# The expert tile's products behind the products with V in each attention step

## The chip, the cores and the metric

One NeuronCore of a Trainium2 chip runs the whole program. The metric is the device time of one execution in microseconds (us), as the median of three runs. Matrix work is done by TensorE (PE in the rows; PEld is its weight load), elementwise work by VectorE (DVE) and ScalarE (ACT), indexed transfers are issued by GpSimd (POOL), plain transfers by SyncE (SP).

## The reference

For 16 images of 64 channels and 56 x 56 pixels, one block of a vision transformer is computed, cut here to what matters:

```
h = tok(x)                                  # 3x3 patches, three small layers, 3136 tokens of 64 channels
h = concat([cls, h])                        # 3137 tokens
a = layernorm(h)
h = h + softmax(a @ a.T / sqrt(64)) @ a     # every token against every token
t = layernorm(h)                            # all 16 images' tokens in one queue
e = argmax(softmax(t @ gate_w + gate_b))    # one of 8 experts, with a capacity
y = relu(t @ w1[e] + b1[e]) @ w2[e] + b2[e]
h = h + y * prob                            # 0 for tokens beyond the capacity
```

## The kernel before, in words

The program runs image by image. For image b an attention stage is followed by a mix stage, in which the rest of image b (context folded, residual, second norm, router) is interleaved with the token stage of image b + 1 (`mix`, L787 on). The experts' work of earlier images is laid into the attention stage: four groups of eight tiles of 128 tokens each.

An attention stage has 100 steps (`STEPS`), four units (`NU`) of 25 key tiles (`NT`); step g treats unit g // 25 and key tile g % 25. In step g:

- TensorE computes the scores S(g) (four matmuls, L697), after the exponentials of step g - 2 have left their bank (`s_exp`);
- ScalarE takes the exponentials (L982 with a row sum, and in the steps for which `twice(g)` holds also L979, the 16-bit high part);
- VectorE makes the high part by a cast (L1386) where ScalarE did not, and the low part el(g) by a subtraction (L1388); `s_el` tells TensorE of it;
- TensorE computes the products with V three steps later (`LAG`): V(k), k = g - 3, four matmuls at L734. They wait for el(k). The first of a unit (k = 25, 50, 75) also waits until ScalarE has copied the unit before out of its banks (`context_out`, L971, in steps 27, 52, 77 after that step's exponentials; it waits for the last V of the unit).

An expert group takes up steps from 17, 35, 53 or 71 (`TURN_STEPS`): in that step eight transposes of the group's records (`turn_records`, L650), from two steps later in every other step one tile's first layer (`hidden`, six matmuls at L662; ScalarE answers with two activations at L958 and `f_ma`), and two steps after each of them its second layer (`result`, four recorded matmuls at L674 and one at L676). So in most odd steps from 19 to 89 TensorE has a `result` and a `hidden`; together they are called E(g) here. After a group's last tile ScalarE copies its results (`result_out`, L964), and VectorE finishes the group in nine parts, one a step, from 19 steps after the turn (`finish_group`). VectorE also places the image before into the expert queue in steps 12 to 30 (`place_...`, not for image 0).

Each engine takes its own instructions in the order written in the program. In a step TensorE's order is: scores of step g; a late token or key turn in a few early steps; the experts' work; the next image's first convolutions at the end of the stage; products with V. `wait_ge` calls stand in that order too.

Of the kernel before, what the change touches and what calls it, by code (L numbers as in the profile page):

```python
# [45 lines left out]
def vit_block_kernel(nc, x, cls_tok, W1, b1, W2, b2, W3, b3, gate_w, gate_b, w1, fb1, w2, fb2, out):  # L46
# [3 lines left out]
    D = C  # L50
    TAPS = 9
    E, _, FF = w1.shape
    T = B * N
    CAP = max(1, -(-5 * T // (4 * E)))
# [56 lines left out]
    RLAG = 2  # L111
    TURN_STEPS = (17, 35, 53, 71)
    HIDDEN_STEPS = tuple(range(s + 2, s + 2 + 2 * GT, 2) for s in TURN_STEPS)
# [35 lines left out]
    with ExitStack() as ctx:  # L149
# [9 lines left out]
        def bank(k, n=512):  # L159
            return ps[:, 512 * k:512 * k + n]  # L160
# [5 lines left out]
        def halves(k):  # L166
            return (ps[:, 512 * (k + 1) - QA:512 * (k + 1)], 0, QA), (ps[:, 512 * (k + 1):512 * (k + 1) + QB], QA, QB)
# [204 lines left out]
        def settle(eng):  # L372

            eng.sem_inc(s_settled, 1)
# [189 lines left out]
        def _(pe):  # L564
# [4 lines left out]
            def conv(t, c):  # L569

                if c >= 1:
                    pe.wait_ge(s_h1, t * NCP + c)
                for kt, (which, r, q) in enumerate(WINDOW):
                    for a in range(2):
                        r0 = r + CROWS * (2 * c + a)
                        last = nc.tensor.matmul(bank(CONV_BANK, CN)[C * a:C * a + C], w1p[:, kt, :],  # L576
                                                (xpa, xpb)[which][:, r0:r0 + CROWS, q:q + W],
                                                start=kt == 0, stop=kt == KT - 1)
                last.then_inc(s_conv, 1)
# [30 lines left out]
            def turn_tokens(t, c):  # L610

                pe.wait_ge(s_sum, t * NCP + (c + 1))
                settle(pe)
                for k in range(tiles_after(c - 1) if c else 0, tiles_after(c)):
                    j = k // 8
                    if k % 8 == 0 and j >= 2:

                        pe.wait_ge(s_hev, t * NG + (j - 1))
                        settle(pe)
                    last = nc.tensor.transpose(bank(TOKEN_BANK[j % 2])[:, D * (k % 8):D * (k % 8 + 1)],  # L620
                                               sums[:, P * k:P * k + P], ident[0:D, 0:D])
                    if k % 8 == 7 or k == NT - 1:
                        last.then_inc(s_w3, 1)


            def turn(t, j):

                pe.wait_ge(s_v3, t * NPART + TURN_PART[j] + 1)
                if j >= 2:

                    pe.wait_ge(s_ka, t * (2 * NG) + 2 * j)
                for a in range(2):
                    dst = bank(TURN_BANK[j][a]).bitcast(F16)
                    for i, k in enumerate(group(j)):
                        last = nc.tensor.transpose(dst[:, P * i:P * i + P], v3[:, k, D * a:D * a + 2 * D],
                                                   ident16[:, :])
                    last.then_inc(s_ta, 1)


            def turn_records(i, p, r):  # L640

                if r == 0:

                    pe.wait_ge(s_ej, 2 * i + (1 if p == 0 else 2))
                    settle(pe)
                pe.wait_ge(f_ld[r], i * 32 + (p * 16 + 16))
                settle(pe)
                dst = bank(FH_BANK).bitcast(F16)
                for t in range(GT):
                    last = nc.tensor.transpose(dst[:, P * t:P * t + P], frec16[:, r, t, :], ident16[:, :])  # L650
                last.then_inc(f_t, 1)
                return nc.values_load_multi_w_load_instructions(
                    ej[0:1, bass.ds(p * HT + r * GT, GT)], engines=[pe.engine], min_val=0, max_val=E - 1,
                    skip_runtime_bounds_check_because="clamped on the chip to 0..E-1")[1]

            def hidden(i, p, r, t, expert, at=FH_BANK):
                if t == 0:

                    pe.wait_ge(f_te, i * 4 + p * 2 + (r + 1))
                for f in range(NF):  # L660
                    for w in range(WP):
                        last = nc.tensor.matmul(bank(at)[:, P * f:P * f + P],  # L662
                                                fw1[:, w, bass.ds(expert * FF + P * f, P)],
                                                fx[:, r, P * t:P * t + P], start=w == 0, stop=w == WP - 1)
                last.then_inc(f_m, 1)

            def result(i, p, r, t, expert):
                pe.wait_ge(f_ma, i * FT + p * HT + (r * GT + t + 1))
                if t == 0:

                    pe.wait_ge(f_ye, FROM + i * 4 + (p * 2 + r))
                dst = bank(FY_BANK)[:, D * t:D * t + D]
                for f in range(NF):
                    nc.tensor.matmul(dst, fh[:, t % 2, f, :], fw2[:, bass.ds(expert * (NF * D) + D * f, D)],  # L674
                                     start=f == 0, stop=False)
                last = nc.tensor.matmul(dst, ones3[:, :], fb2p[:, bass.ds(expert * D, D)], start=False, stop=True)  # L676
                if t == GT - 1:
                    last.then_inc(f_y, 1)


            def attention(b, more):
                base = b * STEPS

                pe.wait_ge(s_ka, b * (2 * NG) + 2)
                settle(pe)
                for g in range(STEPS + LAG):
                    if g < STEPS:
                        u, m = divmod(g, NT)
                        if g in KEYS_AT:
                            pe.wait_ge(s_ka, b * (2 * NG) + KEYS_AT[g])  # L690
                        if g >= 2:

                            pe.wait_ge(s_exp, base + (g - 1))

                        for dst, off, n in halves(2 * (g % 2)):
                            for keys in (kA, kB):
                                last = nc.tensor.matmul(dst, kA[:, P * m:P * m + P],  # L697
                                                        keys[:, u * UQ + off:u * UQ + off + n],
                                                        start=keys is kA, stop=keys is kB)
                        last.then_inc(s_sc, 1)  # L700
                    if g == 1:
                        turn_tokens(b, NCP - 1)
                    if g in LATE_TURN:
                        turn(b, LATE_TURN[g])
                    for q in range(4):
                        if g - RLAG in HIDDEN_STEPS[q]:
                            t = HIDDEN_STEPS[q].index(g - RLAG)
                            result(b, q // 2, q % 2, t, experts[t])
                        if g == TURN_STEPS[q]:
                            experts = turn_records(b, q // 2, q % 2)  # L710
                        if g in HIDDEN_STEPS[q]:
                            t = HIDDEN_STEPS[q].index(g)
                            hidden(b, q // 2, q % 2, t, experts[t])
                    if more and g in EARLY_CONV:
                        if EARLY_CONV[g] == 0:
                            pe.wait_ge(s_pad, (b + 1) * PADS + PADS)
                        conv(b + 1, EARLY_CONV[g])
                    if more and g == EARLY_LOGITS:

                        pe.wait_ge(s_exp, base + STEPS)  # L720
                        tap_logits(b + 1, 0)
                    if g >= LAG:
                        k = g - LAG
                        u, m = divmod(k, NT)
                        if k == 0:

                            pe.wait_ge(s_hev, (b + 1) * NG)
                        if m == 0:

                            pe.wait_ge(s_cev, FROM + b * NU + u)  # L730
                        pe.wait_ge(s_el, FROM + base + (k + 1))
                        for part in (eh, el):
                            for dst, off, n in halves(4):
                                last = nc.tensor.matmul(dst, v3[:, m, 0:2 * D], part[:, k % HR, off:off + n],  # L734
                                                        start=m == 0 and part is eh, stop=m == NT - 1 and part is el)
                        last.then_inc(s_pv, 1)

            def last_experts(p):
                for r in range(2):
# [746 lines left out]
```

## Time and profile before

| what | us |
|---|---|
| median of 3 runs | 4272.29 (4271.61 to 4272.93) |
| the profiled execution, its own time | 4257.85 |
| its span, first to last instruction | 4256.1 |
| TensorE busy | 3784.6 (89% of the span) |
| VectorE busy | 3498.1 (82%) |
| ScalarE busy | 2878.9 (68%) |
| GpSimd busy | 1341.1 (32%) |
| mean granted TensorE clock | 0.95 of 2.4 GHz |

The shares are means over two kinds of stage, attention (some 188 us an image) and mix (59 to 65 us), with different limits. The profile gives one execution; what a change in the order of work is worth must be read from single steps, from which engine stands idle there and what ends its wait. The ends of matmuls are modelled, so two matmuls that follow each other without a pause overlap in the rows: the distance between starts is what counts. A row that ends in "x4" holds four like instructions, the time is from the first one's start to the last one's end.

### The profile page before, as it was taken

How to read it: one execution, taken by the hardware profiler on the slowest of the kernel's cores; microseconds unless marked ns; L12 is line 12 of the kernel's file. 1: busy time of each engine (PE TensorE's matmuls, PEld its weight loads, DVE VectorE, ACT ScalarE, POOL GpSimd, SP SyncE). 2: the span in 40 equal slices, each digit the busy share in tenths (PEclk: the TensorE clock that was granted, in tenths of full speed). 3: DMA queues.
4: the chain of work that ended last, by engine and by line, in shares of the span. 5: the costliest groups of instructions: out<-in, count | busy, mean ns of one | idle time of the engine just before them, and what ended most of it. 6: DMA issues, size and time to landing. Idle time of an engine off the chain costs nothing.

```text
span 4256.1 us, 75865 instructions
## 1 busy us (share of the span) xinstructions
PE 3784.6 (89%) x26016; PEld 2311.6 (54%) x26016; DVE 3498.1 (82%) x5758; ACT 2878.9 (68%) x5917; POOL 1341.1 (32%) x1066
## 2 busy tenths in 40 slices
PE   2898989989899998989999898998989899898975
PEld 1564646556464554646555464655646465564655
DVE  3797979889797988979798897979879798897962
ACT  1776858677685867768586685857768586776842
POOL 1030524224152431415233151422405142241435
PEclk9999999999999999999999999999999999999975
DMA  5200302103030220303012030200303021020001
GB/s 83 31 22 9 57 23 52 33 11 57 16 61 23 41 42 9 60 16 55 20 30 45 4 57 14 54 20 7 56 9 54 14 43 26 5 51 14 19 23 29
DMA packets 175398, 137.78 MB, mean 32 GB/s; under 512 B 78703, under 2 KB 153659, under 8 KB 175032
## 3 DMA queue, kind: packets, MB, share of 16 engines
q0 software_dynamic: 44560, 79.86, 10.6%
q1 hardware_dynamic: 130472, 53.08, 5.2%
q8 instruction: 225, 3.69, 0.4%
q14 instruction: 141, 1.16, 0.1%
HBM read 91.60 MB, written 60.40 MB: 36 GB/s over the span
## 4 chain that ended last, share of the span: by engine, by line
PE 52%; DVE 28%; issue 9%; ACT 8%; SPq 1%; POOL 1%; DMA 0%; DVEq 0%; POOLq 0%; ACTq 0%
PE ps L734 17%; PE ps L697 15%; DVE att L1388 7%; PE ps L576 5%; DVE att L1386 5%; PE ps L590 3%; PE ps L674 3%; PE ps L662 2%; PE ps L754 2%; ACT att L982 2%; PE ps L605 2%; DVE flat L1135 2%; ACT th L878 2%; DVE st L1099 1%; ACT att L979 1%
## 5 line engine op out<-in xcount | busy, mean ns | idle before, releaser
L1388 DVE TENSOR_TENSOR att<-att 128x785 f16<-128x785 f32 x1600 | 1550.3, 977 | 145.1 <-ACT att L982 81.6
L982 ACT ACTIVATE att<-ps 128x785 f32<-128x785 f32 x1600 | 1325.9, 831 | 311.9 <-PE ps L697 263.1
L734 PE MATMUL ps<-att,v 128*128 128x393 f16 (+1 forms) x6400 | 1348.1, 333 | 35.7 <-ACT ctxT L971 17.5
L697 PE MATMUL ps<-kA 128*128 128x393 f16 (+1 forms) x3200 | 1057.5, 330 | 34.3 <-ACT att L982 18.5
L697 PE MATMUL ps<-kB,kA 128*128 128x393 f16 (+1 forms) x3200 | 1057.9, 331 | 0.0
L537 POOL DMA_INDIRECT out_dram<-fo,fidx x560 | 700.1, 1250 | 1063.3 <-DVE fo L1434 789.8
L525 POOL DMA_INDIRECT expert_records<-rec,slot x400 | 479.7, 1199 | 1230.6 <-DVE slot L1299 1113.6
L734 PEld LDWEIGHTS ps<-att,v 128*128 128x128 f16 x6400 | 586.3, 98 | 455.6 <-DVE att L1388 56.5
L1386 DVE CAST att<-att 128x785 f16<-128x785 f32 x1008 | 590.5, 586 | 84.0 <-ACT att L982 46.2
L979 ACT ACTIVATE att<-ps 128x785 f16<-128x785 f32 x592 | 492.1, 831 | 162.1 <-PE ps L697 157.3
L697 PEld LDWEIGHTS ps<-kA 128*128 128x128 f16 x3200 | 312.2, 98 | 307.3 <-ACT att L982 50.1
L878 ACT ACTIVATE th<-ps,b2c 128x784 f32<-128x784 f32 x320 | 284.3, 911 | 227.4 <-DVE flat L1135 151.6
L697 PEld LDWEIGHTS ps<-kB,kA 128*128 128x128 f16 x3200 | 310.4, 97 | 216.1 <-issue 5.7
L590 PE MATMUL ps<-h,w2p 64*128 64x392 f32 x640 | 301.2, 584 | 98.9 <-ACT th L878 96.5
L958 ACT ACTIVATE flat<-ps,fbias 128x128 f32<-128x128 f32 x1120 | 349.7, 370 | 39.7 <-PE ps L662 38.2
L674 PEld LDWEIGHTS ps<-fw,flat 128*128 128x128 f32 x2240 | 338.7, 200 | 37.9 <-issue 2.2
L674 PE MATMUL ps<-fw,flat 128*128 x2240 | 330.3, 272 | 0.6 <-ACT flat L958 0.4
L982 ACT ACTIVATION_READ_ACCUMULATOR att<-ps 128x1 f32 x1600 | 329.9, 206 | 0.0
L662 PE MATMUL ps<-flat,fw 128*128 128x128 f16 x3360 | 303.2, 226 | 7.4 <-ACT flat L953 7.2
L591 PE MATMUL ps<-h,w2p 64*128 64x392 f32 x640 | 301.6, 585 | 0.0
L1135 DVE SCALAR_TENSOR_TENSOR flat<-th,xpa 128x784 f32<-128x784 f32 x256 | 243.3, 972 | 61.4 <-ACT th L878 57.9
L605 PE MATMUL ps<-flat,w3p 128*64 128x392 f32 x1280 | 266.6, 562 | 14.8 <-DVE flat L1135 14.8
(192 smaller groups left out, 3655.6 us busy)
## 6 DMA issues: line engine op xcount, KB each, us to landing
frec<-expert_records SPq DMA_DIRECT2D x70, 528.0 KB, 3.9
xpa<-in_x_dram POOLq DMA_DIRECT2D x32, 784.0 KB
xpb<-in_x_dram POOLq DMA_DIRECT2D x32, 784.0 KB
out_dram<-rec SPq DMA_DIRECT2D x16, 768.0 KB
out_dram<-fo,fidx POOLq DMA_INDIRECT x560
expert_records<-rec,slot POOLq DMA_INDIRECT x400
expert_records<-fillrec POOLq DMA_DIRECT2D x1, 2112.0 KB, 17.8
flat<-in_L_ffn_w_dram SPq DMA_DIRECT2D x2, 512.0 KB
```

Source lines behind the costliest of these rows:

```text
L525: nc.gpsimd.indirect_dma_start(recs, bass.IndirectOffsetOnAxis(slot[:, t:t + 1].bitcast(U32), 0), rec[:, t, :], None, bounds_check=FT * P ...
L537: nc.gpsimd.indirect_dma_start(out_rows, bass.IndirectOffsetOnAxis(fidx[:, r, t:t + 1].bitcast(U32), 0), fo[:, r, D * t:D * t + D], None, ...
L590: nc.tensor.matmul(taps(k)[:, 0:CN], w2p[0:C, kt, :], h1[0:C, c % HB, :], start=True, stop=True)
L662: last = nc.tensor.matmul(bank(at)[:, P * f:P * f + P], fw1[:, w, bass.ds(expert * FF + P * f, P)], fx[:, r, P * t:P * t + P], start=w == ...
L674: nc.tensor.matmul(dst, fh[:, t % 2, f, :], fw2[:, bass.ds(expert * (NF * D) + D * f, D)], start=f == 0, stop=False)
L697: last = nc.tensor.matmul(dst, kA[:, P * m:P * m + P], keys[:, u * UQ + off:u * UQ + off + n], start=keys is kA, stop=keys is kB)
L734: last = nc.tensor.matmul(dst, v3[:, m, 0:2 * D], part[:, k % HR, off:off + n], start=m == 0 and part is eh, stop=m == NT - 1 and part is el)
L878: nc.scalar.activation(th[:, n % TH, :], taps(TAP_BANK[n % Z2B]), ACT.Tanh, scale=0.5, bias=b2c[:, kt:kt + 1]).then_inc(s_th, 1)
L979: nc.scalar.activation(eh[:, g % HR, :], pair(2 * (g % 2)), ACT.Exp, scale=float(D) ** -0.5)
L982: nc.scalar.activation(e32[:, g % ER, :], pair(2 * (g % 2)), ACT.Exp, scale=float(D) ** -0.5, accum_out=rs[:, m, u:u + 1]).then_inc(s_exp, 1)
L1386: nc.vector.tensor_copy(eh[:, g % HR, :], e32[:, g % ER, :]).then_inc(s_eh, 1)
L1388: nc.vector.tensor_tensor(el[:, g % HR, :], e32[:, g % ER, :], eh[:, g % HR, :], ALU.subtract).then_inc(s_el, 1)
```

## The change

In TensorE's `attention` the block of the experts' work is moved from ahead of the early convolutions and the products with V to behind them. Within a step the order becomes: scores, late turns, early convolutions, products with V of step g - 3, experts' work. No instruction, wait or transfer is added, taken away or changed; no other engine's program changes.

```diff
                     if g in LATE_TURN:
                         turn(b, LATE_TURN[g])
+                    if more and g in EARLY_CONV:
+                        ...
+                    if more and g == EARLY_LOGITS:
+                        ...
+                    if g >= LAG:
+                        k = g - LAG
+                        u, m = divmod(k, NT)
+                        ...
+                        pe.wait_ge(s_el, FROM + base + (k + 1))
+                        for part in (eh, el):
+                            ...
+                        last.then_inc(s_pv, 1)
                     for q in range(4):
                         if g - RLAG in HIDDEN_STEPS[q]:
                             t = HIDDEN_STEPS[q].index(g - RLAG)
                             result(b, q // 2, q % 2, t, experts[t])
                         if g == TURN_STEPS[q]:
                             experts = turn_records(b, q // 2, q % 2)
                         if g in HIDDEN_STEPS[q]:
                             t = HIDDEN_STEPS[q].index(g)
                             hidden(b, q // 2, q % 2, t, experts[t])
-                    if more and g in EARLY_CONV:
-                        ...
-                    if more and g == EARLY_LOGITS:
-                        ...
-                    if g >= LAG:
-                        ...
-                        last.then_inc(s_pv, 1)
```

## Rows read from the trace of the kernel before

**Rows 1.** The page's chain of work that ended last, by engine.
```profile
PE 52%; DVE 28%; issue 9%; ACT 8%; SPq 1%; POOL 1%; DMA 0%; DVEq 0%; POOLq 0%; ACTq 0%
```

**Rows 2.** Timeline of TensorE, image 14, step 23: start us, us, engine, line, instruction.
```profile
3693.32 0.56 PE L674 MATMUL ps<-fw,flat 128*128 x4
...
3694.07 0.83 PE L734 MATMUL ps<-att,v 128*128 128x393 f16 x4
3694.74 0.33 PE L697 MATMUL ps<-kA 128*128 128x393 f16 x1
```

**Rows 3.** Timeline of VectorE, image 14: the subtraction that makes el(20).
```profile
3692.89 0.98 DVE L1388 TENSOR_TENSOR att<-att 128x785 f16<-128x785 f32 x1
```

**Rows 4.** Timeline of TensorE, image 14, step 26: first scores, then V(23).
```profile
3698.17 0.33 PE L697 MATMUL ps<-kA 128*128 128x393 f16 x1
...
3699.11 0.34 PE L734 MATMUL ps<-att,v 128*128 128x393 f16 x1
```

**Rows 5.** Timeline of TensorE, image 14, steps 27 and 28: V(24), first scores, V(25).
```profile
3701.21 0.83 PE L734 MATMUL ps<-att,v 128*128 128x393 f16 x4
3701.88 0.33 PE L697 MATMUL ps<-kA 128*128 128x393 f16 x1
...
3702.95 0.84 PE L734 MATMUL ps<-att,v 128*128 128x393 f16 x4 [0.24 <-ACT ctxT L971]
```

**Rows 6.** Timeline of ScalarE, image 14, step 27, behind the exponentials.
```profile
3701.47 0.62 ACT L958 ACTIVATE flat<-ps,fbias 128x128 f32<-128x128 f32 x2
3702.08 0.81 ACT L971 COPY ctxT<-ps 128x785 f32<-128x785 f32 x1
```

**Rows 7.** Timeline of TensorE, image 14, step 34: first scores, then V(31).
```profile
3712.57 0.33 PE L697 MATMUL ps<-kA 128*128 128x393 f16 x1
...
3713.55 0.84 PE L734 MATMUL ps<-att,v 128*128 128x393 f16 x4 [0.16 <-DVE att L1388]
```

**Rows 8.** Timeline of ScalarE, image 14: the row sum that ends exponential 38.
```profile
3721.36 0.23 ACT L982 ACTIVATION_READ_ACCUMULATOR att<-ps 128x1 f32 x1
```

**Rows 9.** Timeline of VectorE, image 14: the cast that reads exponential 38.
```profile
3721.67 0.57 DVE L1386 CAST att<-att 128x785 f16<-128x785 f32 x1
```

**Rows 10.** Timeline of TensorE, image 14, steps 47 and 48: V(44), first scores, V(45).
```profile
3736.15 0.84 PE L734 MATMUL ps<-att,v 128*128 128x393 f16 x4
3736.83 0.33 PE L697 MATMUL ps<-kA 128*128 128x393 f16 x1
...
3737.64 0.84 PE L734 MATMUL ps<-att,v 128*128 128x393 f16 x4
```

**Rows 11.** Timeline of ScalarE, image 14, step 52: unit 1's context copied out.
```profile
3745.51 0.81 ACT L971 COPY ctxT<-ps 128x785 f32<-128x785 f32 x1
```

**Rows 12.** Timeline of TensorE, image 14, step 53: the first products behind the scores.
```profile
3745.83 0.55 PE L674 MATMUL ps<-fw,flat 128*128 x4
```

**Rows 13.** Timeline of TensorE, image 14, step 66: first scores, then V(63).
```profile
3767.95 0.33 PE L697 MATMUL ps<-kA 128*128 128x393 f16 x1
...
3769.36 0.51 PE L734 MATMUL ps<-att,v 128*128 128x393 f16 x2 [0.58 <-DVE att L1388]
```

**Rows 14.** Waits, VectorE's subtraction for products with V: us in total, times, longest.
```profile
DVE att L1388 <- PE ps L734: 15.3, 44, 0.5
```

**Rows 15.** Timeline of TensorE: first scores of images 1, 7, 14 and 15.
```profile
384.23 0.33 PE L697 MATMUL ps<-kA 128*128 128x393 f16 x1 [0.85 <-ACT kB L900]
...
1880.31 0.33 PE L697 MATMUL ps<-kA 128*128 128x393 f16 x1 [0.85 <-ACT kB L900]
...
3649.01 0.33 PE L697 MATMUL ps<-kA 128*128 128x393 f16 x1 [0.85 <-ACT kB L900]
...
3901.58 0.33 PE L697 MATMUL ps<-kA 128*128 128x393 f16 x1 [0.85 <-ACT kB L900]
```

**Rows 16.** Two mix stages (windows): length; PE, PEld, DVE, ACT, POOL busy; clock, DMA.
```profile
1821.30:1880.30 59.00, 48.59 (x306) 25.80 (x306) 41.99 (x79) 26.10 (x35) 7.91 (x5) 0.97 0.07 17
3837.60:3901.60 64.00, 53.96 (x307) 28.63 (x307) 44.34 (x79) 26.26 (x35) 7.66 (x5) 0.87 0.06 14
```

More of the change, by code:

```diff
@@ L704, in attention @@
                         turn(b, LATE_TURN[g])
[L705 to L713, printed above, removed]
                     if more and g in EARLY_CONV:
@@ L736, in attention @@
                         last.then_inc(s_pv, 1)
+                    for q in range(4):
+                        if g - RLAG in HIDDEN_STEPS[q]:
+                            t = HIDDEN_STEPS[q].index(g - RLAG)
+                            result(b, q // 2, q % 2, t, experts[t])
+                        if g == TURN_STEPS[q]:
+                            experts = turn_records(b, q // 2, q % 2)
+                        if g in HIDDEN_STEPS[q]:
+                            t = HIDDEN_STEPS[q].index(g)
+                            hidden(b, q // 2, q % 2, t, experts[t])
             def last_experts(p):
```

## The prediction

> **What bounds the kernel now.** First the chain that ended last: TensorE has 52% of it, VectorE 28% [rows 1], so the two hand the lead to each other. Then TensorE's timeline in one image (14, counted from 0; images 1 to 14 repeat its steps with small differences), to see where it stands still in an attention stage. Step 23 is the common case: the expert products E(23) start at 3693.32, V(20) at 3694.07, the next scores at 3694.74, with no pause [rows 2]. So E takes 0.75 us and four products with V take 0.67; four score matmuls are as long. From step 19 to 89 TensorE runs like this, bound by its own work, but at a few places: it waits for el(k) at steps 26, 34, 47, 48 and 66, where VectorE is behind with placing or finishing, and for a context copy at 28 and 78. The reader is to see that the change costs nothing where TensorE finds its inputs ready in either order, and that only the places near such waits decide.
>
> **The change, part by part.** Nothing is added or taken away; in the 37 odd steps from 17 to 89 of each image the experts' work and V change places.
>
> *What comes later.* `hidden`, `result` and the turn end 0.67 us later, and with them ScalarE's answers. Between the end of E(g) and the end of S(g + 1), which the next exponentials need anyway, there will be 0.67 us; the two activations take 0.61 (from 3701.47 to the next instruction at 3702.08 [rows 6]). They fit: 0. The next `result` comes two steps later and finds them done. A turn's copy and the transfers that follow a finished group come under 1 us later; POOL has 1% and DMA 0% of the chain [rows 1], so 0 for the queues of SP and POOL, which are otherwise not touched.
>
> *What comes earlier.* V(g - 3) asks for el(g - 3) 0.75 us earlier. Where el is not there yet, TensorE now waits, and behind that wait stand E(g) and S(g + 1), which used to fill it. Its gain is that V releases its buffers earlier: VectorE's waits for that are 15.3 us in the whole run [rows 14], the most that could come back. I take 0, since E lies in odd steps from 19 on and a wait would have to stand right behind one.
>
> Now the places, in order, for image 14:
>
> 1. Step 23. el(20) ends at 3692.89 + 0.98 = 3693.87 [rows 3]; what waits starts some 0.06 behind the end that releases it (V(25) at 3702.95 behind the copy's end at 3702.08 + 0.81 = 3702.89 [rows 5, 6]). V(20) starts at 3693.93, the scores of step 24 behind V and E at 3693.93 + 0.67 + 0.75 = 3695.35 in place of 3694.74 [rows 2]: **+0.61**.
> 2. Step 26. TensorE is through with its scores at 3698.17 + 0.67 = 3698.84 and waits to 3699.11 for el(23) [rows 4], whose time VectorE sets: 0.27 are given back, 0.34 stay.
> 3. Step 28. Now E(27) ends at 3701.21 and V(24) at 3701.88 [rows 5]; behind the two activations, which start at 3701.47, the copy of unit 0 starts at 3702.08 [rows 6], 0.20 after V(24) made room on TensorE, and V(25) waits for it. Then E(27) is the one that ends at 3701.88, so the pair starts 0.20 later, at 3702.08, 0.61 later than now. The pair may need less than the 0.61 that lie between it and the copy, since the copy had V(24) to wait for as well: if 0.51 do, V(25) comes 0.51 later, if not, 0.61. I take the lower, as V(24)'s end fits the copy's start: **+0.51**, sum 0.85.
> 4. Step 34. TensorE waits from 3712.57 + 0.67 = 3713.24 to 3713.55 for el(31) [rows 7]: 0.31 given back, 0.54 stay.
> 5. Step 38. VectorE, which has been behind, catches up: exponential 38 ends at 3721.59 [rows 8], the cast starts at 3721.67 [rows 9], 0.05 later than it could. From here VectorE too is late, by 0.49, through the finishing of a group.
> 6. Step 47. V(44) starts as soon as el(44) is there, at 3736.15 [rows 10]. E(47), now ahead of it, fills the wait; behind it, it is added: **+0.75**, so S(48) comes 0.49 + 0.75 = 1.24 later. In step 48 the wait from 3736.83 + 0.67 = 3737.50 to 3737.64 is given back [rows 10]: 1.10 stay.
> 7. Steps 53 and 65. V(50) could start at 3745.83 [rows 12], but the copy of unit 1 ends at 3745.51 + 0.81 = 3746.32 [rows 11]: with the 0.06 a new wait of 0.55. VectorE, again abreast of the exponentials there, is not held by it and is late by the 1.10 that came before. In step 65 V(62), asked for 0.75 earlier, waits for el(62), which takes the 0.55 back; E(65) behind it adds 0.75; and in step 66, where TensorE now stands idle from 3767.95 + 0.67 = 3768.62 to 3769.36, 0.74 [rows 13], until el(63), that is taken back too: 0.
>
> Behind that TensorE's waits are as before. An attention stage gets 1.10 us longer: 0.61 if steps 34 and 38 take places 1 to 3 back wholly and only 0.75 - 0.14 of place 6 is left, 1.5 if step 34 gives nothing back and the copy costs 0.61. 16 x 1.10 = **17.6 us** of attention, 10 to 24 by these ends. From the profiled execution's 4257.85 that makes 4275.5. The median is 14.4 above that execution; I carry the difference over.
>
> **What the mix stages make of it.** They don't add a constant. With the same work (306 and 307 matmuls) one took 59.00 us at a clock of 0.97 and one 64.00 at 0.87 [rows 16]: how often the clock falls to 1.2 GHz there is worth up to 5 us an image. From image 1 to 7 the first scores came every (1880.31 - 384.23) / 6 = 249.35 us; from image 7 to 14 every 252.67, and from 14 to 15 in 252.57 [rows 15]. Nothing in the program sets such a spacing for eight images; it looks like a pattern that holds itself, in which a later start meets the falls of the clock elsewhere and the mix gets shorter. By the Trainium skill, TensorE: Matmul & The Clock Gate, Part 1, what gates the clock runs freely and is not reset by a kernel, so equal work meets it differently; equal mix stages at 0.97 and 0.87 [rows 16] agree. The median's 14.4 us are 14.4 / 3.25 = 4.4 spacings of 252.6 in place of 249.35; with the eight of the profiled execution I take 12 or 13 of the 15 spacings of a timed run to be of the long kind.
>
> **The forecast and its rivals.**
>
> - *The spacing holds* (forecast). The mix gives back 1.10 of the 5 us that it is seen to vary; only image 0's attention is left: 4272.3 + 1.1 = **4273**, own range 4266 to 4280. For it: eight equal spacings; against: nothing shows how large a shift the pattern bears. With it I count the case that the waits take back the 1.10 themselves, which ends at 4272. Chance 0.46.
> - *Slower: E behind V in step 47 and the copy in step 28 count in full.* The mix stays at 64, as the clock falls where the work has its pauses, and these move with it. 4272.3 + 17.6 = 4290, up to 4296; decisive above 0.5 us an image. For it: places 1, 3 and 6 are plain arithmetic; against: the early spacings. Chance 0.25.
> - *Faster: the pattern breaks.* The spacings fall to 249.35 + 1.10 = 250.45: 12.5 x (250.45 - 252.6) = -27, 2.5 x 1.10 + 1.1 = +4, so 4249; if only a part breaks, between that and 4273. For it: six of fifteen spacings already ran so; against: the last eight did not leave the long one. Chance 0.29.
>
> A measurement of this kernel can tell 0.2%, 8.5 us, from no change. Faster 0.29, same 0.46, slower 0.25. The range goes from the broken pattern to the full sum, 4249 to 4291; the far ends of both rivals, some 1 in 10 each, are left out.
>
> **What would show it.** In the changed trace: in steps 23 and 47 a wait of TensorE for VectorE ahead of V(20) and V(44), E right behind V; in step 28 V(25) 1.6 us behind the step's first scores instead of 3702.95 - 3701.88 = 1.07 [rows 5]; in step 53 a wait for the copy; no wait in step 66; attention 1.1 longer. If that is so and the time still doesn't move, the mix stages must be shorter at a higher clock; if they are as long, the full sum is right. The working is wrong if ScalarE's pairs push exponentials back in ordinary steps, or if attention is as long as now.

## The result and the profile after

The changed kernel takes **4254.37 us** (median of 20 runs, 4246.7 to 4259.1), the kernel before beside it 4268.01 (20 runs, 4252.14 to 4276.04; the three of the table further up lie in its upper part). The ratio is 0.9968, 95% interval 0.9961 to 0.9974: **faster by 0.32%**, where the forecast was no change at 4273. The profiled execution of after took 4254.48 us (span 4252.7), that of before 4257.85 (span 4256.1), so the two traces hold only 3.4 us of the 13.6 between the medians: the trace of before is of one of its quicker executions. The mean granted clock goes the same way: 0.956 to 0.960 in the 20 executions of after, 0.950 in the profiled one of before, and 0.944 to 0.948 in the 25 of before that ran beside the experiments below (4258.73 to 4275.09 us).

The chain of work that ended last, by engine, of the changed kernel:

```profile
PE 55%; DVE 25%; ACT 10%; issue 8%; SPq 1%; POOL 1%; DMA 0%; DVEq 0%; POOLq 0%; ACTq 0%
```

TensorE has 55% in place of 52, VectorE 25 in place of 28 and ScalarE 10 in place of 8 [rows 1]: TensorE leads in more of the attention than it did. Its timeline in image 14, at the places that the prediction named (the products with V stand on line 725 now):

```profile
3689.35 0.33 PE L697 MATMUL ps<-kA 128*128 128x393 f16 x1
...
3690.36 0.84 PE L725 MATMUL ps<-att,v 128*128 128x393 f16 x4 [0.18 <-DVE att L1388]
3691.04 0.55 PE L674 MATMUL ps<-fw,flat 128*128 x4
...
3691.80 0.33 PE L697 MATMUL ps<-kA 128*128 128x393 f16 x1
...
3697.89 0.55 PE L674 MATMUL ps<-fw,flat 128*128 x4
...
3698.65 0.33 PE L697 MATMUL ps<-kA 128*128 128x393 f16 x1
...
3700.23 0.84 PE L725 MATMUL ps<-att,v 128*128 128x393 f16 x4 [0.76 <-ACT ctxT L971]
...
3733.09 0.84 PE L725 MATMUL ps<-att,v 128*128 128x393 f16 x4 [0.81 <-DVE att L1388]
3733.77 0.55 PE L674 MATMUL ps<-fw,flat 128*128 x4
...
3734.52 0.33 PE L697 MATMUL ps<-kA 128*128 128x393 f16 x1
...
3735.19 0.83 PE L725 MATMUL ps<-att,v 128*128 128x393 f16 x4
...
3743.92 0.84 PE L725 MATMUL ps<-att,v 128*128 128x393 f16 x4 [0.38 <-ACT ctxT L971]
...
3766.24 0.33 PE L697 MATMUL ps<-kA 128*128 128x393 f16 x1
...
3766.91 0.83 PE L725 MATMUL ps<-att,v 128*128 128x393 f16 x4
3767.58 0.33 PE L697 MATMUL ps<-kA 128*128 128x393 f16 x1
...
3768.39 0.84 PE L725 MATMUL ps<-att,v 128*128 128x393 f16 x4
```

In step 23 TensorE waits for el(20) ahead of V(20); E(23) and the next scores follow 0.68 and 1.44 us behind V's start, where the next scores came 0.67 us behind it [rows 2]. In step 28 V(25) stands 3700.23 - 3698.65 = 1.58 us behind the step's first scores in place of 1.07 [rows 5], and waits for the context copy. In step 47 V(44) waits 0.81 for el(44), and what used to fill that wait stands behind it: 1.43 us from V(44) to the scores of step 48 in place of 0.68 [rows 10]. In step 53 V(50) waits for the copy of unit 1. V(45) and V(63) come 0.67 us behind their step's first scores, so the waits of steps 48 and 66 are gone [rows 10, 13]. The last three rows show a wait that no part of the prediction had: V(64) in step 67 stands 0.81 us behind the scores, a wait of 0.14.

ScalarE's timeline of the changed kernel in step 27, behind the exponentials:

```profile
3698.85 0.62 ACT L958 ACTIVATE flat<-ps,fbias 128x128 f32<-128x128 f32 x2 [0.51 <-PE ps L662]
3699.36 0.81 ACT L971 COPY ctxT<-ps 128x785 f32<-128x785 f32 x1
```

From the pair's start to the copy's start it is now 0.51 us, not the 0.61 of [rows 6]: the copy no longer has V(24) to wait for. Over the whole run TensorE's waits show the same two releasers; first those of before (us in total, times, longest):

```profile
PE ps L734 <- ACT ctxT L971: 17.5, 32, 0.8
PE ps L734 <- DVE att L1388: 16.4, 37, 1.5
```

and those of after:

```profile
PE ps L725 <- ACT ctxT L971: 31.7, 48, 0.9
PE ps L725 <- DVE att L1388: 28.3, 53, 1.5
...
DVE att L1388 <- PE ps L725: 14.2, 42, 0.5
```

The change adds 14.2 us of waiting for the copy and 11.9 for VectorE, and gives VectorE 1.1 back [rows 14].

So attention is dearer, as predicted, and yet the kernel is faster. The windows tell where the time came from. Steps 17 to 90 of the 16 images, in before (length of the windows in us, then busy time by engine):

```profile
sum 2034.50, PE 2003.50 PEld 1352.05 DVE 1911.73 ACT 1639.62 POOL 993.95; mean PE 125.22 PEld 84.50 DVE 119.48 ACT 102.48 POOL 62.12
```

and in after:

```profile
sum 2055.60, PE 1998.93 PEld 1344.90 DVE 1917.51 ACT 1672.37 POOL 978.20; mean PE 124.93 PEld 84.06 DVE 119.84 ACT 104.52 POOL 61.14
```

Of the 15 mix stages (last V to the next image's first scores) three of after, with the columns of [rows 16], and the sum of all 15:

```profile
1824.50:1887.60 63.10, 53.01 (x307) 28.04 (x306) 44.27 (x79) 26.23 (x35) 7.69 (x5) 0.89 0.07 16
...
2579.50:2639.50 60.00, 48.32 (x306) 26.12 (x306) 41.98 (x79) 26.17 (x35) 7.92 (x5) 0.97 0.06 15
2829.40:2892.70 63.30, 52.62 (x307) 27.50 (x305) 46.52 (x81) 26.09 (x35) 7.70 (x5) 0.89 0.06 15
...
sum 915.70, PE 755.86 PEld 406.02 DVE 645.72 ACT 393.16 POOL 118.10; mean PE 50.39 PEld 27.07 DVE 43.05 ACT 26.21 POOL 7.87
```

and the sum of the same 15 in before:

```profile
sum 941.70, PE 784.73 PEld 416.88 DVE 657.24 ACT 393.31 POOL 116.39; mean PE 52.32 PEld 27.79 DVE 43.82 ACT 26.22 POOL 7.76
```

Attention costs 2055.6 - 2034.5 = **21.1 us** more, the mix 941.7 - 915.7 = **26.0 us** less; together -4.9, beside the -3.4 between the spans. The mix's instructions are the same; the eight stages of 63.9 to 64.0 us at a clock of 0.87 that closed the run before (the last is in [rows 16]) are gone, and stages of 60.0 at 0.97 stand between some of 63 at 0.89.

What TensorE does around a fall of its clock is seen when one mix stage is cut up. Image 9, before (columns as in [rows 16]):

```profile
2592.00:2597.50 5.50, 5.50 (x36) 2.56 (x34) 4.68 (x15) 3.21 (x5) 0.00 (x0) 1.00 0.01 3
2597.50:2600.90 3.40, 0.02 (x1) 0.00 (x0) 3.40 (x4) 0.94 (x2) 0.00 (x0) 0.89 0.00 0
2600.90:2613.80 12.90, 12.10 (x42) 6.54 (x44) 6.01 (x5) 6.20 (x7) 3.21 (x1) 0.50 0.00 0
```

and after:

```profile
2596.80:2602.30 5.50, 5.50 (x36) 2.56 (x34) 4.68 (x15) 3.22 (x5) 0.00 (x0) 1.00 0.01 3
2602.30:2605.70 3.40, 0.03 (x1) 0.00 (x0) 3.40 (x4) 0.93 (x2) 0.00 (x0) 1.00 0.00 0
2605.70:2618.60 12.90, 11.71 (x68) 6.95 (x68) 4.38 (x5) 7.95 (x11) 3.49 (x1) 0.87 0.00 0
```

TensorE stands idle for the same 3.4 us in both, busy for 0.02 and 0.03 us of them. In before the clock is at 0.50, that is 1.2 GHz, through all of the next 12.9 us, and 42 matmuls get done in them; in after the mean is 0.87, so it is low for a smaller part of them, and 68 get done.

### The profile page after: what moved, and what is told of

Same layout as the page of the kernel before. It is cut to its first block, busy times and chain, and to the rows that moved or that the text cites. A ratio compares the mean times of both kernels' runs of the same rounds, so it can differ in the third digit from the quotient of the medians.

```text
span 4252.7 us, 75865 instructions
## 1 busy us (share of the span) xinstructions
PE 3753.8 (88%) x26016; PEld 2300.1 (54%) x26016; DVE 3490.0 (82%) x5758; ACT 2911.1 (68%) x5917; POOL 1326.8 (31%) x1066
## 4 chain that ended last, share of the span: by engine, by line
PE 55%; DVE 25%; ACT 10%; issue 8%; SPq 1%; POOL 1%; DMA 0%; DVEq 0%; POOLq 0%; ACTq 0%
PE ps L725 18%; PE ps L697 15%; DVE att L1388 6%; PE ps L576 5%; PE ps L674 4%; DVE att L1386 4%; PE ps L590 3%; PE ps L662 3%; ACT att L982 2%; PE ps L754 2%; ACT th L878 2%; DVE flat L1135 2%; PE ps L605 2%; ACT att L979 2%; DVE st L1099 1%
## 5 line engine op out<-in xcount | busy, mean ns | idle before, releaser
L537 POOL DMA_INDIRECT out_dram<-fo,fidx x560 | 676.4, 1208 | 1104.6 <-DVE fo L1434 830.2
L725 PEld LDWEIGHTS ps<-att,v 128*128 128x128 f16 x6400 | 604.9, 98 | 572.1 <-DVE att L1388 81.9
L590 PE MATMUL ps<-h,w2p 64*128 64x392 f32 x640 | 297.1, 578 | 93.0 <-ACT th L878 91.3
L591 PE MATMUL ps<-h,w2p 64*128 64x392 f32 x640 | 297.0, 578 | 0.0
L576 PE MATMUL ps<-xpa,w1p 128*64 128x392 f32 x1024 | 197.3, 506 | 75.9 <-DVE st L1086 73.2
```

The source lines that it names most:

```text
L537: nc.gpsimd.indirect_dma_start(out_rows, bass.IndirectOffsetOnAxis(fidx[:, r, t:t + 1].bitcast(U32), 0), fo[:, r, D * t:D * t + D], None, ...
L590: nc.tensor.matmul(taps(k)[:, 0:CN], w2p[0:C, kt, :], h1[0:C, c % HB, :], start=True, stop=True)
```

## Experiments

Two theories. **A**: the new order only lengthens attention, by some 1.3 us an image, and the time fell because the shift makes the mix stages meet the falls of the clock elsewhere; any small shift does as much. **B**: the new order itself shortens the mix, since ScalarE's and POOL's answers come at other times. Most experiments use idle matmuls, whose products nobody reads:

```python
def filler(n, at, cols=112):
    for _ in range(n):
        nc.tensor.matmul(ps[:, at:at + cols], ident16[:, :], ones16[:, 0:cols], start=True, stop=True)
```

Ratios are against the kernel before, run on the same chip beside them; it took 4264.58 (median of 9) beside the first four kernels, 4266.35 (9) beside the next four and 4269.19 (7) beside the last three.

### The old order with a pause in step 88

```diff
+                    if g == 88:
+                        filler(23, 7 * 512 + 448, 64)
```

> The old order, with 23 idle matmuls of TensorE (64 columns into a free corner of bank 7) in step 88 of each image, where TensorE is bound by its own work: about 1.2 to 1.3 us, as much as the new order costs an attention stage (19 to 90: 127.20 to 128.47). Theory A (the new order only shifts the mix stages against the falls of the clock, and any shift of this size does the same): attention 1.2 us longer than before, the mix stages spread as in the changed kernel (middle near 61 and not 64.6), ratio 0.995 to 0.999. Theory B (the new order itself makes the mix shorter): mix as before, ratio 1.003 to 1.005.

Measured: 4234.15 us, ratio **0.9929** (0.9915 to 0.9943). Work for nothing makes the old kernel faster, by more than the change does. Steps 17 to 90 sum to 2045.1 us in place of 2034.5, so a pause is worth 10.6 / 16 = 0.66 us, half of what it was meant to be; the 15 mix stages sum to 908.7 in place of 941.7. That is A's direction, and more than A's own number (0.995 to 0.999).

### The new order only where it was thought free

```diff
+                    late = g % 2 == 1 and 17 <= g <= 89 and g not in (19, 21, 23, 27, 47, 53, 65, 67)
```

> The new order in the odd steps from 17 to 89, but not in 19, 21, 23, 27, 47, 53, 65 and 67, where the new order made TensorE wait. Theory A: attention as long as before within 0.2 us, mix stages as before, ratio 0.999 to 1.001. Theory B: three quarters of the steps are in the new order, so the mix is shorter, ratio below 0.998.

Measured: 4226.86 us, ratio 0.9904 (0.9887 to 0.9921), a miss for A, and by the number what B was to give. But attention was not unchanged: V in steps 25, 35, 49 and 63, which had found el ready, now waits for it (step 25 is 0.35 us longer, 63 0.45, 35 and 49 0.16; 26 and 55 give 0.26 and 0.39 back; medians over the images), and steps 17 to 90 sum to 2040.6, 0.38 an image more. The mix sums to 918.6 (the trace is of the slowest of the four executions, 4243.73 us). As this kernel has a shift of its own, it does not tell A from B; it does show that a step without a wait is free only as long as the steps around it stay as they are.

### The falls of the clock filled in at two places, old and new order

```diff
+                        if c == 2 and post:
+                            filler(50, 4 * 512 + 384)
+                        if c == 3 and post:
+                            tap_logits(t, c, range(2, KT - 1))
+                            filler(24, 5 * 512 + 384)
+                            tap_logits(t, c, range(KT - 1, KT))
```

This stands in the mix, behind the turn of the tokens; the first filler lies in the 3.4 us of idleness shown above.

> The old order, and idle matmuls of TensorE (112 columns, into corners of banks 4 and 5 that are written over later) in two places of the mix stage where it stood idle for 3.4 and 1.8 us before the clock fell: 50 behind the second turn of tokens, 24 ahead of the last tap logits of the fourth token group. Theory A: the clock stays at 2.4 GHz there, all mix stages last 58 to 61 us, ratio 0.982 to 0.992. If the falls of the clock are not what makes the mix long, ratio 1.000 or above by the time of the idle matmuls.

> The new order with the same idle matmuls in the mix stage. Theory A: mix stages as in the old order with idle matmuls, attention 1.3 us longer, so 16 x 1.3 = 20 us slower than that kernel, ratio 0.986 to 0.997 to before and 1.003 to 1.006 to the old order with idle matmuls. Theory B: not slower than the old order with idle matmuls.

Measured: 4214.24 us, ratio 0.9877 (0.986 to 0.9893), and 4223.0, ratio 0.9903 (0.9887 to 0.9919). Both are faster than the kernels without idle matmuls, but the fall was not abolished, it moved to the next pause: with the old order ten of the 15 mix stages still last 62.2 to 62.5 us, where A had all of them at 58 to 61. Image 9 with the old order and the two fillers, cut up:

```profile
2579.00:2582.40 3.40, 2.56 (x50) 2.40 (x50) 3.40 (x4) 0.96 (x2) 0.00 (x0) 1.00 0.00 0
2582.40:2595.30 12.90, 11.38 (x61) 6.03 (x62) 7.35 (x5) 7.59 (x10) 3.21 (x1) 0.87 0.01 1
...
2605.50:2609.00 3.50, 1.29 (x10) 0.26 (x5) 3.16 (x12) 1.53 (x3) 0.00 (x0) 0.97 0.00 0
2609.00:2617.50 8.50, 8.10 (x42) 3.52 (x42) 7.93 (x16) 2.51 (x4) 0.00 (x0) 0.61 0.01 2
```

TensorE is busy for 1.29 of 3.50 us and then gets a clock of 0.61. The mix stages sum to 918.9 us with the old order and 891.5 with the new one, so they were still unlike: the pair doesn't yet give the order's own price, and by itself it leaves B standing.

### The same at four places

```diff
-                            filler(50, 4 * 512 + 384)
+                            filler(60, 4 * 512 + 384)
...
+                        filler(14, 4 * 512 + 384)
...
+                    if post:
+                        filler(44, 5 * 512 + 384)
```

The 14 stand between a block's first two router turns, the 44 behind the counts.

> The old order with idle matmuls in four places of the mix stage: 60 behind the second turn of tokens, 14 between the first two router turns, 24 ahead of the last tap logits of the fourth token group, 44 behind the counts. The first and third alone left falls of the clock at 33 us and 53 us behind the attention stage, each behind a pause of TensorE (0.99 and 2.58 us). Theory A: with these pauses filled the mix stages last 58 to 60 us with little or no low clock, ratio 0.978 to 0.987. If falls only move on to the next pause: mix stages of 60 to 63 us, ratio as with two places (0.988).

> The new order with the same idle matmuls in four places. Theory A: with the clock's falls gone from the mix the price of the new order is left bare: attention 1.3 us longer per image, 16 x 1.3 = 20 us slower than the old order with the same idle matmuls (ratio of the two 1.003 to 1.006). Theory B (the new order itself shortens the mix): not slower than it.

Measured: **4206.97** us, ratio 0.9854 (0.9838 to 0.9869), with the old order, and **4224.27**, ratio 0.9896 (0.9881 to 0.9911), with the new one. Their mix stages are equal now. One, and the sum of 15, with the old order:

```profile
2057.10:2116.10 59.00, 54.17 (x448) 32.52 (x448) 41.99 (x79) 26.10 (x35) 7.94 (x5) 1.00 0.07 16
...
sum 885.40, PE 822.32 PEld 498.83 DVE 630.08 ACT 392.55 POOL 119.23; mean PE 54.82 PEld 33.26 DVE 42.01 ACT 26.17 POOL 7.95
```

and with the new one:

```profile
2562.20:2621.20 59.00, 54.18 (x449) 32.53 (x449) 41.99 (x79) 26.12 (x35) 7.94 (x5) 1.00 0.07 16
...
sum 885.70, PE 813.17 PEld 488.00 DVE 630.38 ACT 391.73 POOL 119.41; mean PE 54.21 PEld 32.53 DVE 42.03 ACT 26.12 POOL 7.96
```

Once nothing is left for a shift to win in the mix, the new order is **slower**: by 17.3 us between the medians, 17.4 +- 6.0 between the means of four runs each (95%), a ratio of 1.0041 (1.0027 to 1.0056). Theory B would have left the new order a shorter mix; it has none. That alone is not the end of B: nine of the old order's 15 stages are at a clock of 0.97 and last the same 59.0 to 59.1 us as those at 1.00, so with the pauses filled something else than the clock sets their length, and it could hide a small gain. The plain delay that comes next needs no such gain.

### The old order with a pause as long as the change's price, and with a very short one

```diff
-                        filler(23, 7 * 512 + 448, 64)
+                        filler(46, 7 * 512 + 448, 64)
```

> The old order with 46 idle matmuls in step 88 instead of 23 (those took 0.65 us): 1.25 us, as much as the new order costs. Theory A: mix stages of 60 to 64 us mixed, none repeating at 64.6 for long, ratio 0.993 to 0.999, near the changed kernel's 0.997. Theory B: 1.003 to 1.005.

```diff
-                        filler(23, 7 * 512 + 448, 64)
+                        filler(8, 7 * 512 + 448, 64)
```

> The old order with 8 idle matmuls in step 88: 0.2 us an image. If the repeating long mix stages of the kernel before stand only for one exact length of the rest, 0.2 us are enough to break them: ratio 0.990 to 0.996. If the pattern bears small shifts: 0.998 to 1.002.

Measured: with 46, 4253.75 us, ratio **0.9963** (0.995 to 0.9977); with 8, 4238.85, ratio **0.993** (0.9917 to 0.9944). The 46 lengthen steps 17 to 90 by (2055.9 - 2034.5) / 16 = 1.34 us an image, the change by 21.1 / 16 = 1.32, and the two end within 0.7 us of each other in their medians, with mix stages of 914.3 and 915.7 in sum: a plain delay does all that the change does, and nothing is left for B to explain. Two neighbouring mix stages of the kernel with 46:

```profile
2579.00:2639.00 60.00, 48.33 (x307) 25.86 (x306) 42.00 (x79) 26.26 (x35) 7.96 (x5) 0.97 0.07 15
2829.20:2891.00 61.80, 51.44 (x307) 26.98 (x307) 45.10 (x79) 26.17 (x35) 7.64 (x5) 0.92 0.06 15
```

The 8 cost (2037.9 - 2034.5) / 16 = 0.21 us an image, and that is enough. Two neighbours and the sum of the 15:

```profile
2568.20:2629.00 60.80, 49.12 (x307) 26.39 (x306) 42.12 (x79) 26.26 (x35) 8.00 (x5) 0.94 0.07 15
2818.10:2877.10 59.00, 48.60 (x307) 25.84 (x307) 41.98 (x79) 26.14 (x35) 7.91 (x5) 0.97 0.07 15
...
sum 906.80, PE 740.72 PEld 396.31 DVE 635.38 ACT 393.21 POOL 118.61; mean PE 49.38 PEld 26.42 DVE 42.36 ACT 26.21 POOL 7.91
```

No stage of 64 us at 0.87 is left; the longest has 63.1 at 0.89. This trace is of the quickest of the five executions; the other four, at 4233.93 to 4240.28 us, have nearly the same granted clock, 0.958 to 0.960 against 0.960.

### Three steps alone, and one more place filled

```diff
+                    late = g in (23, 27, 47)
```

(with the fillers at four places), and, with the old and with the new order, the four places and

```diff
+                    if g == 3:
+                        filler(60, 7 * 512)
```

> The new order in steps 23, 27 and 47 alone, with the idle matmuls in four places of the mix stage. By the prediction's places 1, 3 and 6 these three steps carry the whole price: steps 17 to 90 take 128.1 to 128.3 us (127.16 in the old order, 128.43 with all 37 steps), mix stages 59.7, ratio 0.988 to 0.990 (0.985 and 0.990 for none and all). If the price is spread over the 37 steps: 127.3 and ratio 0.986.

> The old order with the idle matmuls in four places of the mix stage and 60 more in step 3 of the attention stage, ahead of the second turn, where TensorE stood idle for 3.5 us before the clock fell. If falls there cost time as they do in the mix: steps 0 to 17 take 33 to 34 us in every image (34.0 to 35.2 without), ratio 0.981 to 0.985. If VectorE and ScalarE set the pace there: 0.985 to 0.986.

> The new order with the idle matmuls of all five places. Steps 17 to 90 take 1.27 us longer per image than in the old order, all else is equal: 18 to 21 us slower than the old order with the five places, ratio 0.985 to 0.990.

Measured: 4224.1 us, ratio 0.9894 (0.9878 to 0.9911), for the three steps: as slow as the whole new order with the same fillers. Steps 17 to 90 sum to 2052.4 against 2034.8 with the old order, 1.10 us an image, and 2054.9 with all of the new one, 1.26: steps 23, 27 and 47 carry nearly the whole price. With the fifth place: 4205.42, ratio 0.9852 (0.9835 to 0.9868), with the old order and 4221.21, ratio 0.989 (0.9874 to 0.9907), with the new one; 16.5 +- 4.4 us between the means of four runs each. The fifth place adds nothing that can be told from the four, and from image 1 on steps 0 to 17 take 34.0 to 34.6 us, not the 33 to 34 of the first guess. That fits the second, VectorE and ScalarE setting the pace there, which no run shows by itself. The best version is the old order with the falls filled in, 1.5% faster than before.

## Why the prediction was wrong

**The step that failed** is "The spacing holds", taken as the likeliest at 0.46: that the spacing of 252.6 us bears a shift of 1.10 us, so that the mix gives back just that. It rested on eight equal spacings. They were equal, but nothing held them against a shift even a fifth as long: with 8 idle matmuls, 0.21 us an image, every stage of 64 us was gone, and the kernel 0.7% faster. What came is the third rival, "the pattern breaks", at 0.29 and 4249; 4254.37 lies between it and the forecast, in the place that it gives when only a part breaks. The mean spacing, from one image's first scores to the next one's, fell from 251.37 to 250.96 (the rival had 250.45). The 249.35 from which that rival started is a mean of six spacings of 247.8 to 251.8, and no pattern of its own. Of the 18.6 us between forecast and result 4.3 lie in the base, 4272.3 as the median of three executions against 4268.0 of twenty. The range of 4249 to 4291 holds the result, as it was drawn to take in both rivals; that says nothing for the mechanism.

**The price in attention** was right in its mechanism at places 1 to 6, had wrong terms at place 7, and was 0.2 us too small in sum: 1.32 us an image against 1.10. By its places, medians over the images of what a step got longer or shorter:

- Places 1 and 2: step 23 was to bring 0.61. It brought 0.36, but steps 19 and 21 had brought 0.16 and 0.07, in sum 0.59; step 26 gave back 0.26 for 0.27.
- Place 3: 0.52 for 0.51. Of the two bounds the lower held, since the pair takes 0.51, as the copy's start shows above.
- Place 4: step 34 gave back 0.33 for 0.31. Places 5 and 6: step 47 0.75, step 48 -0.15 for -0.14, which leaves 1.12 for 1.10.
- Place 7: step 53 brought the 0.55. Step 55 then got 0.39 shorter, which no part of the prediction had (rows below), so that less was left for step 65 to take back: it cost 0.55 and not 0.20. Step 66 gave back 0.75 for 0.74, and step 67 cost 0.15, as V(64) now waits for el(64). In sum +0.11 for 0; that it is so near to 0 is luck, since a gain and two costs that nobody had reckoned with nearly cancel.

The places sum to 1.23. In images 3, 7, 11 and 15 step 83 got 0.2 longer as well, with V(80) waiting for el(80), which makes 1.28; the rest lies in single images and in the rounding of the windows.

Step 55 has a group's first `hidden` and no `result`. ScalarE's copy of the group's turned records (its input) and TensorE's rows in before:

```profile
3748.18 1.05 ACT L953 COPY flat<-ps 128x1024 f16<-128x1024 f16 x1
...
3749.37 0.89 PE L662 MATMUL ps<-flat,fw 128*128 128x128 f16 x6
3750.10 0.83 PE L734 MATMUL ps<-att,v 128*128 128x393 f16 x4
```

and in after:

```profile
3748.14 0.50 PE L662 MATMUL ps<-flat,fw 128*128 128x128 f16 x6
3748.48 0.33 PE L697 MATMUL ps<-kA 128*128 128x393 f16 x1
```

From the six matmuls to what follows them it is 0.73 us in before and 0.34 in after. In before the copy ends at 3748.18 + 1.05 = 3749.23, just 0.14 ahead of them; in the new order V stands in between and gives it time. With step 53 in the old order (the second experiment) step 55 gives the same 0.39, so this is a gain of the new order and no wait of step 53 taken back. That it is the copy which stretches the six fits the rows and was not tested by itself.

"What comes later" at 0 held: from step 17 to 90 no step outside these got longer in the median by more than 0.01, so ScalarE's pairs hold no exponential back; but it left out the gain of step 55, where E, coming later, takes less time. "What comes earlier" at 0 was off by the 1.1 us that VectorE waits less in the whole run.

**Slower, at 0.25**, had the price of attention in full and the mix at 64. Its first half is true, and w2_before and w2_after, the two kernels with four fillers, measure it: 17.3 us for the 17.6 of the sum. Its second half failed with the same assumption as the forecast, that the shift leaves the mix's pauses where the clock falls.

The rule of the Trainium skill that the prediction weighed (TensorE: Matmul & The Clock Gate, Part 1: what gates the clock runs freely and no kernel resets it) agrees with image 9, where the same 3.4 us of idleness leave the clock low for all of the next 12.9 us in one kernel and for a smaller part in the other. It spoke for the broken pattern at least as much as for the one that holds, and should have taken chance from the forecast.

**What stays open.** Why the kernel before ran eight images in step with the falls, and why as little as 0.2 us an image ends that, no run tells. Spacings that repeat are not that kernel's alone: 249.2 us comes five times with 23 idle matmuls in step 88, and six times with the old order and two places filled. That most executions of before, 10 us above the profiled one in the median, have still more long mix stages was worked out from their times; their lower granted clock agrees, and no trace shows it.

## What to carry to other kernels

Where one stage's length depends on when the clock falls, a change elsewhere is measured together with the shift that it causes. Run a plain delay of the same length beside it, as the 46 idle matmuls here; and compare the orders once more with the falls filled in, which turned 0.9968 (0.9961 to 0.9974) into 1.0041 (1.0027 to 1.0056). To cost a reordering, go through the waits place by place: work that fills a wait is free there, and costs its whole length behind it. Look as well at what the moved work itself waited for (step 55).

## What the runs showed of the hardware

Idle matmuls in TensorE's pauses, 142 of 112 columns an image at four places, gave 59.4 us of 4266, more than the change; the mix stages went from 62.8 us in the mean (941.7 / 15) to 59.0 (885.4 / 15), with the clock at 0.97 to 1.00. By the Trainium skill (TensorE: Matmul & The Clock Gate, Part 1) the low clock is the default state and activity releases it; that agrees with the filled stages at 1.00. What had not been expected is that filling the two pauses seen ahead of falls only hands the fall on to a later pause, and that work added to a bound engine, 8 matmuls in 250 us, can make a kernel 0.7% faster.
